# The inverse roots of q's and k's mean squares: one GpSimd power for a seed and three Newton steps on VectorE

## The chip, the cores and the metric

The kernel runs on one core of one Trainium2 chip. The metric is the device time of one execution in microseconds; of three runs of the kernel before, the median is 1034.91 us (1034.66 to 1037.26). The engines are named as in the profile: PE is TensorE (PEld its weight loads), DVE is VectorE, ACT is ScalarE, POOL is GpSimd, SP is SyncE.

## The reference

The input is 32 sequences of 256 tokens with 128 features. Each goes through four layers, each with a layer norm ahead of it and its input added behind it: windowed attention with 16 heads of 8 features ("A"), a feed-forward layer with weights and activations rounded in blocks of 16 to a four-bit grid ("F", chunk 0), single-head causal attention ("B"), and the feed-forward layer once more (chunk 1). The change touches the attention A, where q and k are normalised per head ahead of the scores:

```python
def rmsnorm(x, w):
    x = jnp.clip(x, -10000.0, 10000.0)
    rms = jnp.sqrt(jnp.maximum(jnp.mean(x * x, axis=-1, keepdims=True), EPS) + EPS)
    return x / rms * w            # the guard against non-finite values is left out here

q = rmsnorm(proj(wq_w, wq_b), qn_w)
k = rmsnorm(proj(wk_w, wk_b), kn_w)
```

For one sequence, each of the 128 partitions holds two tokens; with q and k and 16 heads that makes 2 x 2 x 16 = 64 mean squares on a partition, and 64 inverse roots to be found.

## The kernel before, in words

Every engine runs its own list of instructions in order; semaphores tie the lists together. The loop goes over 37 turns. In each turn up to five layers are under way on different sequences, each layer a fixed number of turns behind (`LAG_A1 = 0`, `LAG_A2 = 1`, `LAG_F = (2, 4)`, `LAG_B = 3`): attention A is cut into A1 (layer norm, projections, clip, squares, inverse roots, normalised q and k, values) and A2 (scores, softmax, values, output projection) one turn later. The order of the work within a turn is written out by hand for each engine, in a function called `turn`; an entry with `T1` belongs to the turn before and is finished in this one. All turns are unrolled.

The inverse roots are found in A1 in this way. ACT squares the clipped q and k (L559). DVE sums the squares of each head to `ms` (L791) and adds the epsilon, giving `ms_x` (L797). Then DVE makes a first guess from the bits of `ms_x` (`seed`, L802) and improves it in three Newton steps, each of three instructions (`newton_a` L809, `newton_b` L813, `newton_y` L817). These ten instructions of 128x64 stand one by one between other work in DVE's turn. At last POOL multiplies q and k with the roots (`qk_normed`, L438, tile `qk_n`). The progress of A1 on DVE is counted by one semaphore, `a1_vec`, with 13 steps a sequence.

POOL's turn ends with `h_scaled(T, 0)` (L421, tile f_hs), `h_quantised(T, 0, 0)` (L429, tile f_hq), `qk_normed(T)`, and `h_scaled(T, 1)`; the next turn's list begins with the second tile's `h_quantised` of chunk 0 and then the layer norms. The layer norms take an inverse root on POOL too, as a power with exponent -0.5 of two values on a partition (L388), ahead of it an addition (L386) and behind it a product (L390).

On PE the transposes of `qk_n` (L1064) are the second entry of the next turn; the transposes of `o_n` (L1238), the normalised output of A2, stand right behind them, then the output projection. DVE finishes `o_n` near the end of its turn with a predicated copy (L941) that guards against non-finite values.

Of the kernel before, what the change touches and what calls it, by code (L numbers as in the profile page):

```python
# [22 lines left out]
P = 128  # L23
QD = 32
LAG_A1, LAG_A2, LAG_F, LAG_B = 0, 1, (2, 4), 3
# [2 lines left out]
LN_EPS = 1e-5  # L28
RMS_EPS = 1e-5
CLIP = 10000.0  # L30
RSQRT_SEED = 0x5F3759DF
FP4_BLOCK = 16
FP4_TOP = 6.0
FP4_LEAST = 1e-12
# [58 lines left out]
def build(nc, x_dram, wq, bq, wk, bk, wv, bv, wo, bo, qn_w, kn_w, W_Q, W_K, W_V, w_gate, w_up, w_down, out_dram):  # L93
# [23 lines left out]
    with ExitStack() as ctx:  # L117
        def sb(name, shape, dt=F32):
            return ctx.enter_context(nc.sbuf_tensor(name, shape, dt))
# [4 lines left out]
        def sem(name):  # L124
# [51 lines left out]
        qk_sq = sb("qk_sq", [P, TILES, 2, D])  # L176
        NR = 2 * TILES * H
        ms, ms_x = sb("ms", [P, NR]), sb("ms_x", [P, NR])
        rs_y = sb("rs_y", [P, 4, NR])
        rs_a = sb("rs_a", [P, NR])  # L180
        rs_b = sb("rs_b", [P, NR])
        qk_n = sb("qk_n", [P, TILES, 2, D])
        v_win = sb("v_win", [P, NW, HP, 2, VW])

# [68 lines left out]
        ps_x = bank("ps_x")  # L253

        names = """x_ln_loaded x_res_loaded out_stored
            a_aggr a_ve a_rstd a_nb a_xn a_xt_ps a_xt qk_ps qk_clipped qk_sq a1_vec qk_n
            v_ps v_evac qk_t_ps q_t k_st s_half s_ps mx mx1 mx2 s_shift p pt_ps pt pv a2_vec o_t_ps o_t a_out y1
            b_vec b_aggr b_ve b_rstd b_nb b_xn b_kept b_xt_ps b_xt b_tv_ps b_tv b_s_ps b_bias b_p b_pt_ps b_pt b_out y3""".split()
        for c in range(2):
            names += [f"{n}_{c}" for n in """f_vec f_aggr f_ve f_rstd f_nb f_xn f_kept x_inv f_xs f_xlift f_xr f_xq f_xt_ps f_xt  # L260
                h_inv f_hs f_hlift f_hr f_hq f_gate f_up f_tanh f_g f_h f_ht_ps f_ht f_down y_out""".split()]

        A1_STEPS = "stats ms x y0 a0 b0 y1 a1 b1 y2 a2 b2 y3".split()
        A2_STEPS = "o_rs o_n o_bad o_ok".split()
        B_STEPS = "stats nm rs".split()
        F_STEPS = "stats x_amax x_short x_up h_amax h_short h_up".split()
# [66 lines left out]
        def _(pool):  # L333
# [5 lines left out]
            pool.memset(head_mask[:], 0.0).then_inc(setup_pool, 1)  # L339
            pool.memset(ln_eps[:], LN_EPS)  # L340
            pool.memset(ln_zero[:], 0.0)
            pool.memset(minus_half[:], -0.5).then_inc(setup_pool, 1)
            pool.wait_ge(setup_pool, 7)
            for m in (ident, identb):
# [81 lines left out]
            def h_quantised(T, c, i):  # L426
# [4 lines left out]
                                   h_short[:, c, i * FB:i * FB + FB].unsqueeze(2).to_broadcast([P, FB, FP4_BLOCK]),  # L431
                                   ALU.mult).then_inc(done[f"f_hq_{c}"], 1)

            def qk_normed(T):

                T.wait(done["a1_vec"], LAG_A1, len(A1_STEPS), A1_STEPS.index("y3") + 1)
                T.wait(done["qk_t_ps"], LAG_A1 + 1)
                pool.tensor_tensor(qk_n[:].rearrange("p i a (h d) -> p (i a h) d", d=HD),  # L438
                                   qk_c[:].rearrange("p i a (h d) -> p (i a h) d", d=HD),
                                   rs_y[:, 3].unsqueeze(2).to_broadcast([P, NR, HD]), ALU.mult  # L440
                                   ).then_inc(done["qk_n"], 1)

            def turn(T):
                T1 = T.later(1)
                if T1.on(LAG_F[0]): h_quantised(T1, 0, 1)
                if T.on(LAG_F[0]): f_rstd_nb(T, 0)
                if T.on(LAG_A1): a_rstd_nb(T)
                if T.on(LAG_F[0]): x_scaled(T, 0)
                if T.on(LAG_F[1]): f_rstd_nb(T, 1)
                if T.on(LAG_F[0]): x_quantised(T, 0)  # L450
                if T1.on(LAG_F[1]): h_quantised(T1, 1, 0)
                if T.on(LAG_F[1]): x_scaled(T, 1)
                if T.on(LAG_B): b_rstd_nb(T)
                if T.on(LAG_F[1]): x_quantised(T, 1)
                if T1.on(LAG_F[1]): h_quantised(T1, 1, 1)
                if T.on(LAG_F[0]): h_scaled(T, 0)
                if T.on(LAG_F[0]): h_quantised(T, 0, 0)
                if T.on(LAG_A1): qk_normed(T)
                if T.on(LAG_F[1]): h_scaled(T, 1)

# [182 lines left out]
        def _(dve):  # L643
# [150 lines left out]
            def ms_eps(T):  # L794

                a1_step(T, "ms")
                dve.tensor_scalar(ms_x[:], ms[:], RMS_EPS, 2 * RMS_EPS, ALU.add, ALU.max).then_inc(done["a1_vec"], 1)  # L797

            def seed(T):

                a1_step(T, "x")
                dve.tensor_scalar(rs_y[:, 0].bitcast(I32), ms_x[:].bitcast(I32), -0.5, float(RSQRT_SEED), ALU.mult, ALU.add  # L802
                                  ).then_inc(done["a1_vec"], 1)

            def newton_a(T, j):
                a1_step(T, f"y{j}")
                if j == 0:
                    T.wait(done["qk_n"], LAG_A1 + 1)
                dve.tensor_tensor(rs_a[:], rs_y[:, j], rs_y[:, j], ALU.mult).then_inc(done["a1_vec"], 1)  # L809

            def newton_b(T, j):
                a1_step(T, f"a{j}")
                dve.scalar_tensor_tensor(rs_b[:], rs_a[:], -0.5, ms_x[:], ALU.mult, ALU.mult).then_inc(done["a1_vec"], 1)  # L813

            def newton_y(T, j):
                a1_step(T, f"b{j}")
                dve.scalar_tensor_tensor(rs_y[:, j + 1], rs_b[:], 1.5, rs_y[:, j], ALU.add, ALU.mult  # L817
                                         ).then_inc(done["a1_vec"], 1)


            def x_max(T, c):
# [128 lines left out]
            def turn(T):  # L950
                T1 = T.later(1)
                if T1.on(LAG_F[1]): h_inverse(T1, 1)
                if T1.on(LAG_A2): a_residual(T1)
                if T.on(LAG_F[0]): f_stats(T, 0)
                if T1.on(LAG_B): b_residual(T1)
                if T.on(LAG_A1): a_stats(T)
                if T1.on(LAG_F[1]): h_up(T1, 1)
                if T.on(LAG_F[0]): x_max(T, 0)
                if T.on(LAG_F[0]): x_scales(T, 0)
                if T.on(LAG_F[0]): x_inverse(T, 0)  # L960
                if T1.on(LAG_F[0]): f_residual(T1, 0, 0)
                if T.on(LAG_F[1]): f_stats(T, 1)
                if T.on(LAG_F[0]): x_up(T, 0)
                if T.on(LAG_A2): smax(T, 0, 0)
                if T.on(LAG_F[0]): x_round(T, 0)
                if T.on(LAG_A2): smax_part1(T, 0, 0)
                if T.on(LAG_A2): smax(T, 0, 1)
                if T.on(LAG_A2): smax_part2(T, 0, 0)
                if T1.on(LAG_F[1]): h_round(T1, 1)
                if T.on(LAG_F[1]): x_max(T, 1)  # L970
                if T.on(LAG_A1): qk_clip(T)
                if T.on(LAG_F[1]): x_scales(T, 1)
                if T1.on(LAG_F[0]): f_residual(T1, 0, 1)
                if T.on(LAG_F[1]): x_inverse(T, 1)
                if T.on(LAG_B): b_stats(T)
                if T.on(LAG_F[0]): gate(T, 0, 0)
                if T.on(LAG_F[0]): h(T, 0, 0)
                if T.on(LAG_A2): smax_part1(T, 0, 1)
                if T.on(LAG_A2): smax_part2(T, 0, 1)
                if T.on(LAG_F[1]): x_up(T, 1)  # L980
                if T.on(LAG_F[1]): x_round(T, 1)
                if T.on(LAG_F[0]): gate(T, 0, 1)
                if T.on(LAG_F[0]): h(T, 0, 1)
                if T.on(LAG_A1): ms_sum(T)
                if T1.on(LAG_F[1]): f_residual(T1, 1, 0)
                if T.on(LAG_A1): ms_eps(T)
                if T.on(LAG_F[0]): h_max(T, 0)
                if T.on(LAG_A1): seed(T)
                if T.on(LAG_A1): newton_a(T, 0)
                if T.on(LAG_F[0]): h_scales(T, 0)  # L990
                if T.on(LAG_A1): newton_b(T, 0)
                if T.on(LAG_F[0]): h_inverse(T, 0)
                if T.on(LAG_A1): newton_y(T, 0)
                if T.on(LAG_F[1]): gate(T, 1, 0)
                if T.on(LAG_A2): smax(T, 1, 0)
                if T.on(LAG_A2): smax(T, 1, 1)
                if T.on(LAG_A2): smax_part1(T, 1, 0)
                if T.on(LAG_A1): newton_a(T, 1)
                if T.on(LAG_A2): smax_part2(T, 1, 0)
                if T.on(LAG_A2): smax_part1(T, 1, 1)  # L1000
                if T.on(LAG_A1): newton_b(T, 1)
                if T.on(LAG_F[1]): h(T, 1, 0)
                if T.on(LAG_A1): newton_y(T, 1)
                if T.on(LAG_A2): smax_part2(T, 1, 1)
                if T.on(LAG_F[0]): h_up(T, 0)
                if T.on(LAG_F[1]): gate(T, 1, 1)
                if T.on(LAG_A1): newton_a(T, 2)
                if T.on(LAG_F[0]): h_round(T, 0)
                if T.on(LAG_A1): newton_b(T, 2)
                if T.on(LAG_B): b_max(T)  # L1010
                if T.on(LAG_F[1]): h(T, 1, 1)
                if T.on(LAG_B): b_max_scaled(T)
                if T1.on(LAG_F[1]): f_residual(T1, 1, 1)
                if T.on(LAG_A1): newton_y(T, 2)
                if T.on(LAG_F[1]): h_max(T, 1)
                if T.on(LAG_A2): o_sums(T)
                if T.on(LAG_A2): o_normed(T)
                if T.on(LAG_F[1]): h_scales(T, 1)
                if T.on(LAG_A2): o_bad_found(T)
                if T.on(LAG_A2): o_guarded(T)  # L1020
                if T.on(LAG_B): b_sums(T)
# [302 lines left out]
```

## Time and profile before

| what | value |
|---|---|
| median of 3 runs | 1034.91 us |
| the profiled execution's own time | 1034.93 us |
| its span, first to last instruction | 1033.2 us |
| mean granted TensorE clock | 0.969 of full |
| busy: PE, DVE, ACT, POOL | 84%, 80%, 63%, 49% of the span |
| chain that ended last: PE, ACT, DVE, POOL | 62%, 14%, 10%, 2% |

Busy time is the sum of an engine's instructions; it says how full an engine is, not whether anything waits for it. The chain that ended last is followed back from the last instruction to what released each one; an engine's share in it says how much of the span hangs on that engine. In the table of stages each engine has its busy microseconds and, in brackets, its number of instructions, and PEclk is the granted clock of TensorE as a share of full speed. In the timeline the bracket at the end of a row is the idle time of the engine ahead of the instruction and the instruction that ended it.

### The profile page before, as it was taken

The page shows a single profiled execution, that of the slowest core. Times are in us where ns is not written, and L with a number is a line of the kernel's source. Part 1 is how long each engine was busy: PE and PEld are TensorE (multiplying, and loading weights), DVE is VectorE, ACT ScalarE, POOL GpSimd, SP SyncE. Part 2 cuts the span into 40 slices and gives each one's busy share as a digit, 9 for nine tenths or more (in the row PEclk, how much of TensorE's full clock was granted, in tenths as well). Part 3 has the DMA queues.
Part 4 walks back from the last instruction along what each step waited for, and adds up shares of the span by engine and source line. Part 5 has one row for each costly group of instructions (what it writes and reads, how often), then busy time and mean ns, then how long its engine had stood idle before and what let it go on. Part 6 is the DMA issues. An engine that isn't in the chain of part 4 may idle for free.

```text
span 1033.2 us, 33492 instructions
## 1 busy us (share of the span) xinstructions
PE 865.3 (84%) x12145; PEld 598.1 (58%) x12145; DVE 828.5 (80%) x2886; ACT 655.3 (63%) x1506; POOL 502.0 (49%) x902
## 2 busy tenths in 40 slices
PE   0577889999888888899989889989998888898654
PEld 0345556666666666666666666666666666665443
DVE  7346788898888888889888888888988888888642
ACT  0244676677767766667767766766777676765431
POOL 4112445455555554455555555545555555544431
PEclk9978999999999999999999999999999999999876
DMA  1000001100111101100011110111001110100000
GB/s 54 16 16 3 22 28 33 33 24 16 33 33 32 33 28 33 32 31 18 24 33 32 33 32 28 33 33 34 17 23 33 32 33 28 33 28 27 21 16 16
DMA packets 42916, 28.60 MB, mean 28 GB/s; under 512 B 3648, under 2 KB 42752, under 8 KB 42752
## 3 DMA queue, kind: packets, MB, share of 16 engines
q1 hardware_dynamic: 41808, 25.91, 8.2%
q8 instruction: 98, 1.61, 0.7%
q14 instruction: 66, 0.54, 0.2%
q10 hardware_dynamic: 944, 0.54, 0.2%
HBM read 9.66 MB, written 4.19 MB: 13 GB/s over the span
## 4 chain that ended last, share of the span: by engine, by line
PE 62%; ACT 14%; DVE 10%; issue 10%; POOL 2%; DMA 1%; SPq 1%; DVEq 0%; POOLq 0%; ACTq 0%
PE ps_s L1029 9%; PE ps_m L1029 9%; PE ps_g L1029 9%; PE ps_x L1029 7%; PE ps_u L1029 7%; PE ps_a L1029 7%; PE ps_pt L1107 6%; PE ps_x L1161 3%; ACT v_win L471 3%; ACT f_ht L471 3%; ACT k_st L548 2%; ACT f_hlift L501 2%; ACT a_xn L524 2%; PE ps_u L1154 1%; DVE f_bn L649 1%
## 5 line engine op out<-in xcount | busy, mean ns | idle before, releaser
L429 POOL TENSOR_TENSOR f_hq<-f_hr,h_short 128x352 f32<-128x352 f32 x128 | 100.7, 787 | 154.7 <-DVE f_hr L674 154.7
L421 POOL TENSOR_TENSOR f_hs<-f_h,h_inv 128x704 f32<-128x704 f32 x64 | 88.8, 1388 | 175.9 <-DVE h_inv L851 175.9
L1029 PE MATMUL ps_x<-wd_t,f_ht 128*128 128x128 f32 x768 | 120.4, 295 | 16.8 <-ACT f_ht L471 16.8
L1029 PEld LDWEIGHTS ps_x<-wd_t,f_ht 128*128 128x128 f32 x768 | 101.6, 197 | 45.9 <-ACT f_ht L471 26.0
L471 ACT ACTIVATE probs_t<-ps_pt 128x512 f32<-128x512 f32 x128 | 76.1, 595 | 63.1 <-PE ps_pt L1107 63.1
L1029 PE MATMUL ps_g<-wgu_t,f_xt 128*128 128x352 f32 x256 | 104.8, 491 | 2.3 <-ACT f_xt L471 0.5
L1029 PE MATMUL ps_u<-wgu_t,f_xt 128*128 128x352 f32 x256 | 98.9, 468 | 0.0
L496 ACT ACTIVATE probs<-ps_s 128x512 f32<-128x512 f32 x128 | 76.5, 598 | 27.3 <-PE ps_s L1029 25.7
L768 DVE TENSOR_REDUCE mx<-ps_s 128x8 f32<-128x512 f32 x128 | 84.5, 681 | 6.5 <-PE ps_s L1029 6.5
L1161 PE MATMUL ps_x<-ident,f_hq 128*128 128x128 f32 x384 | 69.1, 291 | 24.2 <-POOL f_hq L429 14.1
L471 ACT ACTIVATE f_ht<-ps_x 128x384 f32<-128x384 f32 x128 | 63.9, 499 | 34.2 <-PE ps_x L1161 31.4
L1107 PE MATMUL ps_pt<-ident,probs 128*128 128x128 f32 x512 | 79.9, 279 | 3.7 <-ACT probs_t L471 2.6
L1029 PE MATMUL ps_s<-mx,identb 128*128 128x512 bf16 x256 | 77.0, 383 | 4.1 <-DVE mx L779 4.0
L524 ACT ACTIVATE f_xn<-y_in,f_nb,f_rstd 128x128 f32<-128x128 f32 x128 | 56.2, 486 | 38.2 <-issue 27.9
L877 DVE SCALAR_TENSOR_TENSOR f_g<-f_tanh,ps_g 128x352 f32<-128x352 f32 x128 | 65.4, 511 | 17.7 <-ACT f_tanh L491 15.8
L1107 PEld LDWEIGHTS ps_pt<-ident,probs 128*128 128x128 f32 x512 | 58.0, 142 | 37.1 <-ACT probs L496 17.0
L1029 PE MATMUL ps_s<-k_st,q_t 32*32 32x256 f32 x2048 | 79.4, 378 | 0.0
L1161 PEld LDWEIGHTS ps_x<-ident,f_hq 128*128 128x128 f32 x384 | 45.5, 146 | 57.9 <-issue 39.8
L885 DVE TENSOR_TENSOR f_h<-f_g,ps_u 128x352 f32<-128x352 f32 x128 | 66.5, 519 | 8.0 <-PE ps_u L1029 1.8
L491 ACT ACTIVATE f_tanh<-ps_g 128x352 f32<-128x352 f32 x128 | 59.6, 466 | 20.2 <-PE ps_g L1029 17.3
L671 DVE SCALAR_TENSOR_TENSOR f_hu<-f_hlift,f_hs 128x704 f32<-128x704 bf16 x64 | 57.1, 891 | 10.4 <-ACT f_hlift L501 10.0
L1029 PEld LDWEIGHTS ps_g<-wgu_t,f_xt 128*128 128x128 f32 x256 | 41.7, 194 | 33.5 <-ACT f_xt L471 18.3
(184 smaller groups left out, 2232.8 us busy)
## 6 DMA issues: line engine op xcount, KB each, us to landing
f_res<-y_in SPq DMA_DIRECT2D x64, 128.0 KB, 2.0
x_ln<-in_L_attn_a_x_dram SPq DMA_DIRECT2D x32, 128.0 KB, 2.3
x_res<-in_L_attn_a_x_dram SPq DMA_DIRECT2D x32, 128.0 KB, 2.8
b_res<-y_out SPq DMA_DIRECT2D x32, 128.0 KB, 2.2
out_dram<-y_out SPq DMA_DIRECT2D x32, 128.0 KB, 1.8
ffn_raw<-in_L_ffn_w_down_dram ACTq DMA_DIRECT2D x1, 176.0 KB, 6.3
ffn_raw<-in_L_ffn_w_gate_dram ACTq DMA_DIRECT2D x2, 64.0 KB, 4.7
ffn_raw<-in_L_ffn_w_up_dram ACTq DMA_DIRECT2D x2, 64.0 KB, 5.5
```

What stands on the lines that cost most here:

```text
L421: pool.tensor_tensor(f_hs[:, c].rearrange("p (b k) -> p b k", k=FP4_BLOCK), f_h[:, c].rearrange("p i (b k) -> p (i b) k", k=FP4_BLOCK), h_ ...
L429: pool.tensor_tensor(f_hq[:, c, i, 0:FF].rearrange("p (b k) -> p b k", k=FP4_BLOCK), f_hr[:, c, i * FF:i * FF + FF].rearrange("p (b k) -> ...
L471: return act.activation(out, in_, ACT.Copy)
L491: act.activation(f_tanh[:, c, i], ps_g[:, 0:FF], ACT.Tanh).then_inc(done[f"f_tanh_{c}"], 1)
L496: act.activation(probs[:, i, b], ps_s[b][:], ACT.Exp).then_inc(done["p"], 1)
L524: z = act.activation(out[:, i], x[:, i], ACT.Identity, bias=nb[:, i:i + 1], scale=rstd[:, i:i + 1])
L768: dve.tensor_reduce(mx[:, i, b * 8:b * 8 + 8], ps_s[b][:].rearrange("p (a c) -> p a c", c=WIN), AX, ALU.max, negate=True).then_inc(done["m ...
L877: dve.scalar_tensor_tensor(f_g[:, c, i], f_tanh[:, c, i], 1.0, ps_g[:, 0:FF], ALU.add, ALU.mult).then_inc(done[f"f_g_{c}"], 1)
L885: dve.tensor_tensor(f_h[:, c, i], f_g[:, c, i], ps_u[:, 0:FF], ALU.mult).then_inc(done[f"f_h_{c}"], 1)
L1029: return pe.matmul(out, lhsT, rhs, start=start, stop=stop, skip_group_check=True)
L1107: z = pe.transpose(ps_pt[:, a * P:a * P + P], probs[:, i, r, a * P:a * P + P], ident[:])
L1161: z = pe.transpose(ps_x[:, k * P:k * P + P], f_hq[:, c, i, k * P:k * P + P], ident[:])
```

## The change

The seed and the nine Newton instructions leave DVE's list; `ms_x` stays. POOL gets one instruction more, a power of the 64 values of `ms_x` with a tile that holds -0.5, right ahead of `qk_normed`, which now waits for it by a semaphore of its own (`qk_rs`). `ms_eps` on DVE waits until the power of the sequence before has read `ms_x`. The semaphore `a1_vec` counts 3 steps instead of 13. One memset of the exponents is added ahead of the loop.

```diff
-        rs_y = sb("rs_y", [P, 4, NR])
-        rs_a = sb("rs_a", [P, NR])
-        rs_b = sb("rs_b", [P, NR])
+        qk_rs = sb("qk_rs", [P, NR])
+        qk_half = sb("qk_half", [P, NR])
...
-        A1_STEPS = "stats ms x y0 a0 b0 y1 a1 b1 y2 a2 b2 y3".split()
+        A1_STEPS = "stats ms x".split()
...
+            pool.memset(qk_half[:], -0.5)
...
+            def qk_rstd(T):
+                T.wait(done["a1_vec"], LAG_A1, len(A1_STEPS), A1_STEPS.index("x") + 1)
+                T.wait(done["qk_n"], LAG_A1 + 1)
+                pool.tensor_tensor(qk_rs[:], ms_x[:], qk_half[:], ALU.pow).then_inc(done["qk_rs"], 1)
+
             def qk_normed(T):
 
-                T.wait(done["a1_vec"], LAG_A1, len(A1_STEPS), A1_STEPS.index("y3") + 1)
+                T.wait(done["qk_rs"], LAG_A1)
                 T.wait(done["qk_t_ps"], LAG_A1 + 1)
...
-                                   rs_y[:, 3].unsqueeze(2).to_broadcast([P, NR, HD]), ALU.mult
+                                   qk_rs[:].unsqueeze(2).to_broadcast([P, NR, HD]), ALU.mult
...
                 if T.on(LAG_F[0]): h_quantised(T, 0, 0)
+                if T.on(LAG_A1): qk_rstd(T)
                 if T.on(LAG_A1): qk_normed(T)
                 if T.on(LAG_F[1]): h_scaled(T, 1)
...
             def ms_eps(T):
 
                 a1_step(T, "ms")
+                T.wait(done["qk_rs"], LAG_A1 + 1)
                 dve.tensor_scalar(ms_x[:], ms[:], RMS_EPS, 2 * RMS_EPS, ALU.add, ALU.max).then_inc(done["a1_vec"], 1)
-
-            def seed(T):
...
-            def newton_a(T, j):
...
-            def newton_b(T, j):
...
-            def newton_y(T, j):
...
```

The calls of `seed`, `newton_a`, `newton_b` and `newton_y` are taken out of DVE's turn; the order of what remains is as it was.

## Rows read from the trace of the kernel before

**Rows 1.** The page: busy time of each engine; then the chain that ended last, by engine.
```profile
PE 865.3 (84%) x12145; PEld 598.1 (58%) x12145; DVE 828.5 (80%) x2886; ACT 655.3 (63%) x1506; POOL 502.0 (49%) x902
...
PE 62%; ACT 14%; DVE 10%; issue 10%; POOL 2%; DMA 1%; SPq 1%; DVEq 0%; POOLq 0%; ACTq 0%
```

**Rows 2.** Timeline of POOL, one turn: start, duration (us), line, tiles [idle before, releaser].
```profile
487.55 0.79 POOL L429 TENSOR_TENSOR f_hq<-f_hr,h_short 128x352 f32<-128x352 f32 x1 [4.04 <-DVE f_hr L674]
489.05 1.08 POOL L438 TENSOR_TENSOR qk_n<-qk_c,rs_y 128x512 f32<-128x512 f32 x1 [0.71 <-DVE rs_y L817]
492.30 1.39 POOL L421 TENSOR_TENSOR f_hs<-f_h,h_inv 128x704 f32<-128x704 f32 x1 [2.18 <-DVE h_inv L851]
...
494.89 0.20 POOL L385 TENSOR_TENSOR f_nm<-ln_zero,f_mv 128x2 f32<-128x2 f32 x1 [0.46 <-DVE f_mv L654]
...
495.32 0.69 POOL L388 TENSOR_TENSOR f_rstd<-f_ve,minus_half 128x2 f32<-128x2 f32 x1
496.09 0.20 POOL L390 TENSOR_TENSOR f_nb<-f_nm,f_rstd 128x2 f32<-128x2 f32 x1
...
517.73 1.08 POOL L438 TENSOR_TENSOR qk_n<-qk_c,rs_y 128x512 f32<-128x512 f32 x1 [0.71 <-DVE rs_y L817]
```

**Rows 3.** Table of stages, two of one turn: PE, PEld, DVE, ACT, POOL; clock, DMA.
```profile
490.19:500.19 10.00, 7.52 (x116) 5.49 (x117) 7.47 (x33) 7.55 (x20) 6.49 (x14) 1.00 0.19 57
500.19:518.87 18.68, 18.44 (x264) 12.65 (x264) 17.55 (x57) 12.75 (x30) 8.91 (x14) 1.00 0.05 15
```

**Rows 4.** The chain of waits in order of time: start, us, what.
```profile
488.43 0.44 PE ps_pt L1107 x4
...
491.40 0.45 DVE o_n L941
...
491.90 0.44 PE ps_a L1238 x2
```

**Rows 5.** Groups of instructions on DVE: count, busy us, mean ns, idle before.
```profile
L809 DVE TENSOR_TENSOR rs_a<-rs_y 128x64 f32<-128x64 f32 x96 | 21.2, 221 | 1.2
L817 DVE SCALAR_TENSOR_TENSOR rs_y<-rs_b,rs_y 128x64 f32<-128x64 f32 x96 | 19.8, 206 | 0.3
L802 DVE TENSOR_SCALAR rs_y<-ms_x 128x64 int32<-128x64 int32 x32 | 5.9, 185 | 0.1
```

**Rows 6.** Timeline of DVE, same turn.
```profile
479.81 0.18 DVE L797 TENSOR_SCALAR ms_x<-ms 128x64 f32<-128x64 f32 x1
...
486.45 0.22 DVE L809 TENSOR_TENSOR rs_a<-rs_y 128x64 f32<-128x64 f32 x1
486.58 0.89 DVE L674 SCALAR_TENSOR_TENSOR f_hr<-f_hlift,f_hu 128x704 f32<-128x704 bf16 x1
```

**Rows 7.** Timeline of PE, same turn.
```profile
490.18 0.66 PE L1064 MATMUL ps_g<-ident,qk_n 128*128 128x128 f32 x4 [0.18 <-POOL qk_n L438]
491.90 0.44 PE L1238 MATMUL ps_a<-ident,o_n 128*128 128x128 f32 x2 [1.06 <-DVE o_n L941]
```

**Rows 8.** Groups of instructions on POOL.
```profile
L429 POOL TENSOR_TENSOR f_hq<-f_hr,h_short 128x352 f32<-128x352 f32 x128 | 100.7, 787 | 154.7 <-DVE f_hr L674 154.7
L421 POOL TENSOR_TENSOR f_hs<-f_h,h_inv 128x704 f32<-128x704 f32 x64 | 88.8, 1388 | 175.9 <-DVE h_inv L851 175.9
L388 POOL TENSOR_TENSOR b_rstd<-b_ve,minus_half 128x2 f32<-128x2 f32 x32 | 22.1, 691 | 2.5
L386 POOL TENSOR_TENSOR b_ve<-b_mv,ln_eps 128x2 f32<-128x2 f32 x32 | 6.3, 197 | 0.0
```

**Rows 9.** Table of stages, two of the drain.
```profile
956.00:959.00 3.00, 0.20 (x2) 0.23 (x3) 1.33 (x6) 0.88 (x2) 0.93 (x3) 1.00 0.00 0
960.00:966.00 6.00, 5.11 (x14) 3.31 (x15) 3.47 (x14) 2.07 (x6) 4.53 (x9) 0.50 0.06 22
```

**Rows 10.** Timeline of POOL and DVE, one of the first turns.
```profile
86.96 0.79 POOL L429 TENSOR_TENSOR f_hq<-f_hr,h_short 128x352 f32<-128x352 f32 x1 [2.76 <-DVE f_hr L674]
87.05 0.78 DVE L817 SCALAR_TENSOR_TENSOR rs_y<-rs_b,rs_y 128x64 f32<-128x64 f32 x1
```

More of the change, by code:

```diff
@@ L30 @@
 CLIP = 10000.0
-RSQRT_SEED = 0x5F3759DF
 FP4_BLOCK = 16
@@ L255, in build @@
         names = """x_ln_loaded x_res_loaded out_stored
-            a_aggr a_ve a_rstd a_nb a_xn a_xt_ps a_xt qk_ps qk_clipped qk_sq a1_vec qk_n
+            a_aggr a_ve a_rstd a_nb a_xn a_xt_ps a_xt qk_ps qk_clipped qk_sq a1_vec qk_rs qk_n
             v_ps v_evac qk_t_ps q_t k_st s_half s_ps mx mx1 mx2 s_shift p pt_ps pt pv a2_vec o_t_ps o_t a_out y1
@@ L796, in ms_eps @@
                 a1_step(T, "ms")
+                T.wait(done["qk_rs"], LAG_A1 + 1)
                 dve.tensor_scalar(ms_x[:], ms[:], RMS_EPS, 2 * RMS_EPS, ALU.add, ALU.max).then_inc(done["a1_vec"], 1)
-            def seed(T):
-                a1_step(T, "x")
-                dve.tensor_scalar(rs_y[:, 0].bitcast(I32), ms_x[:].bitcast(I32), -0.5, float(RSQRT_SEED), ALU.mult, ALU.add
-                                  ).then_inc(done["a1_vec"], 1)
-            def newton_a(T, j):
[L806 to L809, printed above, removed]
-            def newton_b(T, j):
-                a1_step(T, f"a{j}")
-                dve.scalar_tensor_tensor(rs_b[:], rs_a[:], -0.5, ms_x[:], ALU.mult, ALU.mult).then_inc(done["a1_vec"], 1)
-            def newton_y(T, j):
-                a1_step(T, f"b{j}")
-                dve.scalar_tensor_tensor(rs_y[:, j + 1], rs_b[:], 1.5, rs_y[:, j], ALU.add, ALU.mult
-                                         ).then_inc(done["a1_vec"], 1)
             def x_max(T, c):
@@ L987, in turn @@
                 if T.on(LAG_F[0]): h_max(T, 0)
-                if T.on(LAG_A1): seed(T)
-                if T.on(LAG_A1): newton_a(T, 0)
                 if T.on(LAG_F[0]): h_scales(T, 0)
-                if T.on(LAG_A1): newton_b(T, 0)
                 if T.on(LAG_F[0]): h_inverse(T, 0)
-                if T.on(LAG_A1): newton_y(T, 0)
                 if T.on(LAG_F[1]): gate(T, 1, 0)
@@ L997, in turn @@
                 if T.on(LAG_A2): smax_part1(T, 1, 0)
-                if T.on(LAG_A1): newton_a(T, 1)
                 if T.on(LAG_A2): smax_part2(T, 1, 0)
                 if T.on(LAG_A2): smax_part1(T, 1, 1)
-                if T.on(LAG_A1): newton_b(T, 1)
                 if T.on(LAG_F[1]): h(T, 1, 0)
-                if T.on(LAG_A1): newton_y(T, 1)
                 if T.on(LAG_A2): smax_part2(T, 1, 1)
@@ L1006, in turn @@
                 if T.on(LAG_F[1]): gate(T, 1, 1)
-                if T.on(LAG_A1): newton_a(T, 2)
                 if T.on(LAG_F[0]): h_round(T, 0)
-                if T.on(LAG_A1): newton_b(T, 2)
                 if T.on(LAG_B): b_max(T)
@@ L1013, in turn @@
                 if T1.on(LAG_F[1]): f_residual(T1, 1, 1)
-                if T.on(LAG_A1): newton_y(T, 2)
                 if T.on(LAG_F[1]): h_max(T, 1)
```

## The prediction

> **What bounds the kernel now.** I read the page first. TensorE (PE) is busy 84% of the span and carries 62% of the chain that ended last; VectorE (DVE) is busy 80% but carries 10% of that chain, GpSimd (POOL) 49% and 2% [rows 1]. So ten DVE instructions fewer are worth something only where DVE is waited for, and more time on POOL costs something only where POOL is. For that I took one steady turn of the loop apart. A turn takes 28.68 us: qk_n begins at 489.05 and again at 517.73 [rows 2]. The table of stages cuts the turn in two [rows 3]: from 500.19 to 518.87 PE is busy 18.44 of 18.68 us, at full clock, so it alone sets the pace there; in the ten microseconds before, no engine is full, and a chain of small waits goes round PE, DVE, ACT and POOL. The chain of waits names its start: DVE's last o_n instruction at 491.40, then PE's transpose of o_n at 491.90 [rows 4].
>
> **What is removed.** One seed (185 ns) and three Newton steps of three instructions, two of 221 ns (of the like rows one stands) and one of 206 ns, all 128x64 [rows 5]: 0.185 + 3 x 0.648 = 2.13 us of DVE time a turn, 68 us over 32 sequences. All of it lies at DVE's end of the stretch in which PE is full, so PE covers it: I cost the removal at 0 of the path. What becomes earlier is small: the rounding f_hr begins 0.13 us after the Newton instruction ahead of it [rows 6], so f_hr, and POOL's f_hq behind it, come at most 0.13 us earlier. Bounds: 0 to 0.13 x 32 = 4 us gained. Were the PE cover gone, all 68 us would count; nothing in the rows says that it goes.
>
> **What is added, and where.** One POOL power of 128x64, between f_hq of chunk 0 (tile 0) and qk_n. Its input ms_x is written at 479.81 [rows 6], but it can't use POOL's 4.04 us of idle time ahead of f_hq: it stands in POOL's order behind f_hq, which ends at 487.55 + 0.79 = 488.34 [rows 2]. Call its duration X. qk_n then waits for the power's own semaphore; between the small power of the layer norm and the product behind it, which wait the same way, 0.08 us pass (495.32 + 0.69 to 496.09) [rows 2]. qk_n takes 1.08 us [rows 2], and PE starts its transposes 0.05 us after qk_n's end (490.13 to 490.18) [rows 2, 7]. So PE starts them at 488.34 + X + 0.08 + 1.08 + 0.05 = 489.55 + X, where it is 490.18 now. They occupy PE for 0.44 us, as the four transposes of another tile do [rows 4], and behind them in PE's order stands the transpose of o_n. That one starts at 491.90 after 1.06 us in which PE waits for DVE [rows 7]. It is late by S = 489.55 + X + 0.44 - 491.90 = X - 1.91 us. Below X = 1.91 nothing is late; above it every microsecond of the power is a microsecond of every turn, since from that transpose on the small waits follow each other (o_n, the output projection, y_in, the layer norm) and the PE stretch comes behind them.
>
> Queued behind the power on POOL are qk_n, f_hs of chunk 1 (at 492.30 now), f_hq (tile 1) and f_nm (at 494.89 now). After qk_n, which ends at 489.50 + X, f_hs and f_hq need 1.39 + 0.79 us [rows 8], so f_nm can begin at 491.68 + X; with the whole turn late by S it would be due at 494.89 + X - 1.91 = 492.98 + X. POOL is 1.3 us early: its queue adds nothing to S. The new wait of ms_eps on the power of the sequence before is met a turn ahead.
>
> **How long is X?** The trace has no 128x64 power. Nearest rows [rows 8]: a POOL power of 128x2 takes 691 ns, an addition of the same shape 197 ns, and products of 352 and 704 elements 787 and 1388 ns, or 1.71 ns an element. The power's excess over the addition is 494 ns for two elements, and nothing shows whether it is paid once or per element.
> - Lower end, paid once: 0.691 + 62 x 0.00171 = 0.80 us.
> - Upper end, paid per element: 494 / 2 = 247 ns each, 0.197 + 62 x 0.00171 + 64 x 0.247 = 16.1 us.
> - Half paid once, half per element: 0.197 + 0.106 + 0.247 + 64 x 0.1235 = 8.5 us.
> I take 16.1 us. The nearest row is the power itself; the two-element addition shows that starting an instruction with two operands is within its 197 ns; what is left must be mostly the arithmetic of the power, and there are two elements of it. If the second element's power is worked out behind the first's, the price is per element. A part paid once, or elements that overlap, would bring X down, so I keep both ends.
>
> The Trainium skill (GPSIMD Engine Reference, "Elementwise — side-by-side cycle accounting") puts a two-input elementwise instruction on this engine at about 2.6 cycles an element, which at the 1.2 GHz that it gives is an estimate of 2.2 ns; the products here show 1.71 ns, and the 128x2 power is 494 ns over the addition. By that rule the sum would be that of the lower end, no change; the same page ("Performance pitfalls for Q7 kernels") warns of chains of dependent fp32 arithmetic, paid element by element, which speaks for the upper one.
>
> **The sum.** S = 16.1 - 1.9 = 14.2 us, in each of the 32 turns that read a qk_n: 454 us. To that comes TensorE's clock. Where PE waits long in the drain, it is busy 0.20 of 3.00 us, and then stands at 0.50 of full clock (1.2 in place of 2.4 GHz) for six microseconds in which it is busy 5.11 us [rows 9]. A PE that waits some 14 us in each turn will start again at half clock; six such microseconds do three microseconds' work less, of which the small waits hide a part (PE is busy 7.52 of the 10 us in question [rows 3]). Bounds 0 and 3 us a turn, I take the middle, 1.5 x 32 = 48 us. The span goes from 1033.2 to 1033.2 + 454 + 48 = 1535 us; the profiled execution is 1.7 us longer than its span (1034.93), and it equals the median of the runs (1034.91). Forecast: 1537 us.
>
> **Rivals.**
> - *Partly shared price.* Half of the excess paid once, X = 8.5: S = 6.6, 32 x 6.6 = 211 us, with the clock 48 us, 1294 us. For it: nothing excludes it, and the elements of a wide instruction can overlap where two can't. Between this and the lower end lies everything from 1050 us up: X = 4 gives S = 2.1, 67 us, 1102 us without the clock. Against: the products, which do overlap, do not have the 494 ns.
> - *Paid once: not slower.* X = 0.80, below 1.91: o_n stays the last event, qk_n ends at 489.50 + 0.80 = 490.30, where it is 490.13 now, and PE has 1.06 us of slack for that. 1035 us, or down to 1031 us if the earlier f_hr counts. It decides up to X = 1.91. For it: POOL is idle half the time, and the other POOL instructions pay 1.71 ns an element. Against: 494 ns over the addition at two elements.
> - *DVE and POOL shut each other out.* A Newton instruction with two SBUF operands that began at 87.05 took 0.78 us in place of its mean of 0.21 [rows 5, 10], and ended as POOL's f_hq ended that had begun at 86.96. While the power runs, DVE's predicated copy into o_n at 491.40 [rows 4], which also reads two SBUF operands, can be held so. It then starts at the power's end, 488.34 + X, if that is later than 491.40, so from X = 3.06; the transpose of o_n follows 0.50 us later and is late by X - 3.06, which is less than S. If it takes its turn ahead of qk_n, qk_n loses its 0.45 us: 14 us more, 1551 us. It can add a little, not decide.
> - *The removal counts.* If DVE were what sets the PE stretch after all, up to 2.13 us a turn come back, 68 us: 967 us with a cheap power. Rows 3 speak against it, since PE has 0.24 us idle there.
>
> **How the numbers follow.** Price mostly per element (X over 11): 0.47. Partly shared (X from 2 to 11): 0.34. Paid once or nearly, at no change: 0.12. Faster, with DVE's time partly coming back or f_hr's 4 us: 0.07. A measurement of this kernel tells about 0.3% (3 us) from no change. So slower has 0.81, same 0.12, faster 0.07. The first case runs from X = 11 without the clock (9.1 x 32 = 291, 1326 us) to X = 16.1 with 3 us of clock (1035 + 454 + 96 = 1585 us). The range takes in the second too, from X = 2.5 (S = 0.6, 19 us): 1054 to 1585 us. About 0.2 are left out, nearly all of them below.
>
> **What would show it.** The POOL group of the 128x64 power gives X at once: 16 us by my sum, below 1 us by the third. PE's transposes of qk_n should show a wait for POOL of about X - 0.6 us each turn, where it is 0.18 us now [rows 7]; their distance from turn to turn should be 28.68 + S; DVE's busy time should fall by 68 us with no gain from it; the granted clock, full in both stages now [rows 3], should fall after each wait. I am wrong if X is under 1.9 us, or if the turn grows by less than X - 1.9.

## The result and the profile after

The changed kernel takes 1362.17 us (median of 4 runs, 1360.82 to 1363.67), against 1034.79 us before (4 runs beside it): a ratio of 1.316, 95% interval 1.313 to 1.320. That is slower, and inside the stated range; the forecast of 1537 us is 175 us too high.

The page of the changed kernel: busy time, granted clock in 40 slices, the chain that ended last by engine, and two groups of instructions.

```profile
span 1361.6 us, 33236 instructions
...
PE 920.5 (68%) x12145; PEld 657.0 (48%) x12145; DVE 793.1 (58%) x2566; ACT 655.9 (48%) x1506; POOL 834.5 (61%) x935
...
PEclk9997778889888878998888889888878988888986
...
POOL 43%; issue 28%; PE 16%; DVE 7%; ACT 5%; DMA 1%; POOLq 0%; SPq 0%; DVEq 0%; ACTq 0%
...
L436 POOL TENSOR_TENSOR qk_rs<-ms_x,qk_half 128x64 f32<-128x64 f32 x32 | 337.5, 10548 | 18.1 <-DVE ms_x L803 18.1
L1039 PE MATMUL ps_g<-ident,qk_n 128*128 128x128 f32 x128 | 35.7, 433 | 310.8 <-POOL qk_n L442 310.8
```

What to see: the power takes 10.55 us, not 16.1 and not 0.80. POOL now heads the chain with 43%, where it had 2% [rows 1], and PE has lost 310.8 us waiting for qk_n. The granted clock, at nine tenths or more through the whole steady part before, is below that in most slices. POOL as a whole is still only 61% busy: it is not full, it is late at one place.

One steady turn, on POOL and then on PE and DVE (timeline: start, duration, line, tiles, idle time before and its releaser); [rows 2] and [rows 7] are the same entries before.

```profile
645.35 0.79 POOL L428 TENSOR_TENSOR f_hq<-f_hr,h_short 128x352 f32<-128x352 f32 x1 [4.48 <-DVE f_hr L679]
646.10 10.55 POOL L436 TENSOR_TENSOR qk_rs<-ms_x,qk_half 128x64 f32<-128x64 f32 x1
656.72 1.07 POOL L442 TENSOR_TENSOR qk_n<-qk_c,qk_rs 128x512 f32<-128x512 f32 x1
657.75 1.39 POOL L420 TENSOR_TENSOR f_hs<-f_h,h_inv 128x704 f32<-128x704 f32 x1
659.10 0.79 POOL L428 TENSOR_TENSOR f_hq<-f_hr,h_short 128x352 f32<-128x352 f32 x1
663.09 0.20 POOL L384 TENSOR_TENSOR f_nm<-ln_zero,f_mv 128x2 f32<-128x2 f32 x1 [3.21 <-DVE f_mv L659]
...
657.85 1.12 PE L1039 MATMUL ps_g<-ident,qk_n 128*128 128x128 f32 x4 [9.91 <-POOL qk_n L442]
658.76 0.64 PE L1213 MATMUL ps_a<-ident,o_n 128*128 128x128 f32 x2
...
649.27 0.44 DVE L926 COPY_PREDICATED o_n<-o_bad,zeros 128x256 f32<-128x256 uint8 x1
...
661.78 0.43 DVE L932 TENSOR_TENSOR y_in<-ps_a,x_res 128x256 f32<-128x256 f32 x1 [11.69 <-PE ps_a L1004]
```

The links are those that were forecast: f_hq ends at 646.14, the power runs, qk_n follows 0.07 us behind it, PE's transposes begin 0.06 us after qk_n, and the transpose of o_n comes right behind. PE now waits for POOL and no longer for o_n. Behind qk_n, POOL does f_hs and f_hq and then waits 3.21 us ahead of f_nm: its queue is early, as argued.

The table of stages of that turn (columns as in [rows 3]; the eighth is the granted clock):

```profile
646.14:657.85 11.71, 1.78 (x103) 1.42 (x102) 3.28 (x12) 1.40 (x5) 11.63 (x3) 0.79 0.19 58
657.85:661.78 3.93, 3.93 (x19) 3.87 (x20) 0.00 (x1) 1.46 (x5) 2.04 (x2) 0.50 0.00 0
661.78:666.17 4.39, 3.59 (x67) 2.80 (x67) 3.18 (x14) 3.12 (x9) 2.85 (x7) 0.84 0.02 6
666.17:685.77 19.60, 18.77 (x197) 12.30 (x196) 17.40 (x54) 14.32 (x31) 9.18 (x19) 1.00 0.02 8
```

During the wait the clock falls, and the 3.93 us of PE work behind it run at 0.50, that is 1.2 GHz. From qk_n to qk_n, sequences 5 to 31 (counted from 0), the mean turn was 28.77 us before and is 39.29 us now: 10.5 us more.

### The profile page after: what moved, and what is told of

It reads as the page before. It is cut to its first block, busy times and chain, and to the rows that moved or that the text cites. A ratio compares the mean times of both kernels' runs of the same rounds, so it can differ in the third digit from the quotient of the medians.

```text
span 1361.6 us, 33236 instructions
## 1 busy us (share of the span) xinstructions
PE 920.5 (68%) x12145; PEld 657.0 (48%) x12145; DVE 793.1 (58%) x2566; ACT 655.9 (48%) x1506; POOL 834.5 (61%) x935
## 4 chain that ended last, share of the span: by engine, by line
POOL 43%; issue 28%; PE 16%; DVE 7%; ACT 5%; DMA 1%; POOLq 0%; SPq 0%; DVEq 0%; ACTq 0%
POOL qk_rs L436 24%; POOL f_hq L428 4%; POOL f_hs L420 3%; PE ps_g L1039 3%; POOL qk_n L442 2%; PE ps_a L1004 2%; PE ps_m L1004 2%; PE ps_x L1136 2%; POOL f_rstd L387 2%; POOL f_xq L412 2%; ACT k_st L553 2%; POOL b_rstd L387 1%; PE ps_m L1201 1%; PE ps_s L1004 1%; POOL f_xs L403 1%
## 5 line engine op out<-in xcount | busy, mean ns | idle before, releaser
L436 POOL TENSOR_TENSOR qk_rs<-ms_x,qk_half 128x64 f32<-128x64 f32 x32 | 337.5, 10548 | 18.1 <-DVE ms_x L803 18.1
L1039 PE MATMUL ps_g<-ident,qk_n 128*128 128x128 f32 x128 | 35.7, 433 | 310.8 <-POOL qk_n L442 310.8
L932 DVE TENSOR_TENSOR y_in<-ps_a,x_res 128x256 f32<-128x256 f32 x32 | 13.6, 425 | 350.3 <-PE ps_a L1004 350.3
L476 ACT ACTIVATE o_t<-ps_a 128x256 f32<-128x256 f32 x32 | 12.3, 385 | 341.1 <-PE ps_a L1213 341.1
L1039 PEld LDWEIGHTS ps_g<-ident,qk_n 128*128 128x128 f32 x128 | 22.9, 216 | 314.6 <-POOL qk_n L442 314.6
L1136 PE MATMUL ps_x<-ident,f_hq 128*128 128x128 f32 x384 | 78.9, 323 | 26.5 <-POOL f_hq L428 14.5
L384 POOL TENSOR_TENSOR f_nm<-ln_zero,f_mv 128x2 f32<-128x2 f32 x64 | 14.4, 225 | 116.7 <-DVE f_mv L659 116.7
L1136 PEld LDWEIGHTS ps_x<-ident,f_hq 128*128 128x128 f32 x384 | 54.1, 165 | 60.9 <-issue 42.5
```

What stands on the lines that cost most here:

```text
L436: pool.tensor_tensor(qk_rs[:], ms_x[:], qk_half[:], ALU.pow).then_inc(done["qk_rs"], 1)
L476: return act.activation(out, in_, ACT.Copy)
L1039: z = pe.transpose(ps_g[:, a * L + i * P:a * L + i * P + P], qk_n[:, i, a], ident[:])
L1136: z = pe.transpose(ps_x[:, k * P:k * P + P], f_hq[:, c, i, k * P:k * P + P], ident[:])
```

## The experiments

Theory from this trace: of these 10.5 us, X - 1.91 = 10.55 - 1.91 = 8.64 us are the place of the power in POOL's order, some 2 us are PE's half clock behind the wait, and the removal of the Newton steps is worth next to nothing. Rivals: that POOL's added work counts wherever it stands; that the removal was a gain which the power hides; that POOL and DVE hold each other up.

**The change without the price of the power.**

```diff
-pool.tensor_tensor(qk_rs[:], ms_x[:], qk_half[:], ALU.pow).then_inc(done["qk_rs"], 1)
+pool.tensor_tensor(qk_rs[:], ms_x[:], qk_half[:], ALU.mult).then_inc(done["qk_rs"], 1)
```

> The changed kernel with the power replaced by a product of the same two tiles: the ten VectorE instructions stay removed, the wait and the place stay, only the price of the power goes (the roots are not computed). Theory: the whole loss is the price of the power; the product takes about 0.197 + 62 x 0.00171 = 0.30 us, so qk_n ends earlier than before and the turn is 28.68 - 0.14 us: 1034.8 - 0.14 x 32 = 1030 us, within 1029 to 1034. Rival, the removal was worth VectorE's 2.13 us a turn and was only hidden by the loss: about 967 us. Rival, the added waits (of ms_eps and of qk_n) cost by themselves: 1040 us or more.

Measured 1035.2 us (12 runs) beside 1037.6 us: ratio 0.997, interval 0.995 to 0.9997. That is 1 us above the stated range, but 2.4 us less than the kernel before beside it. In its trace PE waits for o_n again, as before the change, and not for POOL:

```profile
663.05 0.65 PE L1039 MATMUL ps_g<-ident,qk_n 128*128 128x128 f32 x4
664.94 0.44 PE L1213 MATMUL ps_a<-ident,o_n 128*128 128x128 f32 x2 [1.24 <-DVE o_n L926]
```

So the whole loss comes with the power's price: with a cheap instruction at the same place and with the same waits nothing is lost. Taking ten DVE instructions out of each turn and adding this one is worth 0.3% (about 3 us), not the 68 us of their durations. A cheaper inverse root on POOL at this place could bring no more than about that.

**The power added, nothing removed.** The kernel before, its Newton steps kept and used:

```diff
+            def qk_rstd(T):
...
+                pool.tensor_tensor(qk_rs[:], ms_x[:], qk_half[:], ALU.pow).then_inc(done["qk_rs"], 1)
             def qk_normed(T):
+                T.wait(done["qk_rs"], LAG_A1)
...
+                if T.on(LAG_A1): qk_rstd(T)
                 if T.on(LAG_A1): qk_normed(T)
...
+                T.wait(done["qk_rs"], LAG_A1 + 1)
                 dve.tensor_scalar(ms_x[:], ms[:], RMS_EPS, 2 * RMS_EPS, ALU.add, ALU.max).then_inc(done["a1_vec"], 1)
```

> The kernel before, with the Newton steps kept and used, plus the same power at the same place in GpSimd's order, its result read by nobody but waited for by qk_n. Theory without exclusion: the cost is the power's place alone, 1362 plus the 0.14 us a turn that the removal gave, 1366 us (1362 to 1370). Theory with exclusion of VectorE's instructions with two SBUF operands by a running GpSimd instruction: the last Newton instruction, which now begins 0.4 us into the power, is held until its end, and the maximum of h, o_rs, o_n and its guard (3.0 us) come behind it; the transpose of o_n is then late by about 1.1 us more a turn: about 1400 us, and the group of the last Newton instruction shows up to 10 us.

Measured 1360.04 us (ratio 1.313, 1.308 to 1.317): the changed kernel's time again. The first theory's 1366 us allowed for 4 us from the removal; they are not seen here. The theory with exclusion falls: the last Newton instruction ran while the power did, in 0.21 us as without it [rows 5].

```profile
644.77 10.54 POOL L440 TENSOR_TENSOR qk_rs<-ms_x,qk_half 128x64 f32<-128x64 f32 x1
...
645.23 0.21 DVE L828 SCALAR_TENSOR_TENSOR rs_y<-rs_b,rs_y 128x64 f32<-128x64 f32 x1
```

**TensorE kept busy in the wait.**

```diff
+WARM = 14
...
-                T.wait(done["qk_n"], LAG_A2)
                 T.wait(done["f_g_0"], LAG_F[0] + 1, TILES)
                 T.wait(done["f_g_1"], LAG_F[1] + 1, TILES)
+                for n in range(WARM):
+                    mm(ps_g[:, 0:FF], ident[:], wgu_t[:, 0])
+                T.wait(done["qk_n"], LAG_A2)
```

> The changed kernel with 14 matmuls of 128x352 more on TensorE in each turn, ahead of the wait for qk_n (some 8.3 us of the 9.9 us that TensorE idles there; they write a bank that the transposes overwrite). Theory: about 1.8 us a turn of the loss are TensorE's half clock after the wait (0.47 us in the transposes of qk_n, 1.34 us from the transpose of o_n to y_in), so the time falls by 1.8 x 30 = 54 us less a few us in the first turns, where there is less idle time: 1305 to 1320 us, granted clock near 1. Rival, these 1.8 us are waits on other engines: no change, 1362 us, or slower by what the matmuls add.

Measured 1305.06 us (ratio 1.259, 1.255 to 1.264), 57 us less than the changed kernel, with more work done. The same stage in the table of stages of this kernel, then the transposes in its timeline:

```profile
673.94:676.07 2.13, 2.10 (x18) 1.86 (x18) 0.00 (x1) 0.94 (x3) 2.04 (x2) 1.00 0.00 0
```

```profile
673.94 0.66 PE L1042 MATMUL ps_g<-ident,qk_n 128*128 128x128 f32 x4 [1.42 <-POOL qk_n L443]
674.44 0.38 PE L1216 MATMUL ps_a<-ident,o_n 128*128 128x128 f32 x2
```

From the transposes of qk_n to y_in it takes 2.13 us at full clock, where the changed kernel takes 3.93. The mean turn is 37.18 us: 8.41 more than before, where X - 1.91 is 8.64, and 2.11 less than with the half clock. So of the 10.5 us 8.41 are the power's place and 2.11 are TensorE's clock.

**One operand in place of two.** In the changed kernel f_nb, one of POOL's small layer-norm products, takes 0.89 us where it took 0.20 [rows 2]; a DVE rounding instruction (f_hu) runs from 0.03 us ahead of its start to 0.06 us ahead of its end.

```diff
-                lifted(f_hu[:, c], f_hs[:, c], f_hlift[:, c]).then_inc(done[f"f_vec_{c}"], 1)
+                if c:
+                    dve.tensor_scalar(f_hu[:, c], f_hlift[:, c], FP4_HALVES, 0.0, ALU.max, ALU.add
+                                      ).then_inc(done[f"f_vec_{c}"], 1)
+                else:
+                    lifted(f_hu[:, c], f_hs[:, c], f_hlift[:, c]).then_inc(done[f"f_vec_{c}"], 1)
```

> The changed kernel with the first rounding instruction of chunk 1 (f_hu) reading one SBUF operand in place of two (it leaves out the addition of f_hs, so the rounded values are not those of the reference). Theory: f_hu now starts while GpSimd's layer norm of chunk 0 is at f_nb and holds it for 0.69 us on the path, because both want a second SBUF operand; with one operand f_nb takes 0.20 us and a turn is 0.69 us shorter: 1362 - 0.69 x 30 = 1341 us. Rival, f_nb's 0.89 us have another cause: f_nb stays at 0.89 us and the time at 1362, but for what a shorter f_hu gives (up to 0.4 us off the path).

Measured 1359.31 us (ratio 1.311, 1.306 to 1.316): no change. The timeline of the changed kernel, then the same of this one:

```profile
664.26 0.86 DVE L676 SCALAR_TENSOR_TENSOR f_hu<-f_hlift,f_hs 128x704 f32<-128x704 bf16 x1
664.29 0.89 POOL L389 TENSOR_TENSOR f_nb<-f_nm,f_rstd 128x2 f32<-128x2 f32 x1
```

```profile
663.78 0.50 DVE L852 TENSOR_SCALAR f_hu<-f_hlift 128x704 f32<-128x704 bf16 x1
663.81 0.52 POOL L389 TENSOR_TENSOR f_nb<-f_nm,f_rstd 128x2 f32<-128x2 f32 x1
```

Both theories miss. f_nb lasts as long as f_hu runs, and beside an instruction with one operand it does so too; with the hold 0.37 us shorter the mean turn is 39.22 us, where it was 39.29. So f_nb follows f_hu's length, and this hold does not set the time. My count of 0.69 us a turn for it was wrong.

**The price by size.** Four instructions in place of one:

```diff
-pool.tensor_tensor(qk_rs[:], ms_x[:], qk_half[:], ALU.pow).then_inc(done["qk_rs"], 1)
+o = 0
+for n in (4, 8, 16, 36):
+    z = pool.tensor_tensor(qk_rs[:, o:o + n], ms_x[:, o:o + n], qk_half[:, o:o + n], ALU.pow)
+    o += n
+z.then_inc(done["qk_rs"], 1)
```

> The changed kernel with the power cut into four instructions, of 4, 8, 16 and 36 of the 64 values, one behind the other at the same place. Theory, a price per element and a small one per instruction: through 691 ns for 2 elements and 10.55 us for 64 goes a line of 0.376 us plus 0.159 us an element; so the groups show 1.01, 1.65, 2.92 and 6.10 us, in sum 11.7 us, 1.13 us a turn more than the one instruction: 1362 + 1.13 x 32 = 1398 us. Rival, a price per block of elements or one that falls for wide instructions: the points leave the line, for instance 4 and 8 values at the price of 16.

```profile
L438 POOL TENSOR_TENSOR qk_rs<-ms_x,qk_half 128x36 f32<-128x36 f32 x32 | 195.9, 6123 | 0.0
L438 POOL TENSOR_TENSOR qk_rs<-ms_x,qk_half 128x16 f32<-128x16 f32 x32 | 92.9, 2904 | 0.0
L438 POOL TENSOR_TENSOR qk_rs<-ms_x,qk_half 128x8 f32<-128x8 f32 x32 | 52.4, 1637 | 0.0
...
L438 POOL TENSOR_TENSOR qk_rs<-ms_x,qk_half 128x4 f32<-128x4 f32 x32 | 32.3, 1008 | 17.4 <-DVE ms_x L807 17.4
```

The means (the number behind the busy time, in ns) lie within 25 ns of the line 0.376 + 0.159 n us. The time is 1403.64 us (ratio 1.355, 1.349 to 1.361), 41 us more for three instructions more a turn, where 36 us were expected. So the power's price is 0.159 us an element and 0.376 us an instruction.

**The power ahead of f_hq.**

```diff
-                if T.on(LAG_F[0]): h_quantised(T, 0, 0)
                 if T.on(LAG_A1): qk_rstd(T)
                 if T.on(LAG_A1): qk_normed(T)
+                if T.on(LAG_F[0]): h_quantised(T, 0, 0)
```

> The changed kernel with the power and qk_n moved ahead of f_hq of chunk 0 in GpSimd's order, into the 4.5 us in which GpSimd waits there. Theory: what costs is where the power ends, not that GpSimd works 10.55 us more a turn. It can start behind f_hs instead of behind f_hq, qk_n ends some 5.2 us earlier, and the transpose of o_n is late by about 3.4 us a turn: 1030 + 3.4 x 32 = 1139 us at full clock, up to 1197 us if TensorE still falls to half clock (1.8 us a turn). Rival, GpSimd's added time counts wherever it stands, because f_hq is then late instead: about 1362 us.

Measured 1210.15 us (ratio 1.168, 1.162 to 1.173). The power, then PE's transposes behind it:

```profile
605.57 10.55 POOL L436 TENSOR_TENSOR qk_rs<-ms_x,qk_half 128x64 f32<-128x64 f32 x1
...
617.32 1.11 PE L1039 MATMUL ps_g<-ident,qk_n 128*128 128x128 f32 x4 [4.65 <-POOL qk_n L442]
```

The same work on POOL at another place saves 152 us, so it is the place that costs. It is 13 us above the upper end that I gave; 6 of them are the base, which I took at 1030 us where the kernel before took 1035.84 beside it. The turn, 34.14 us in the mean, has the half clock behind PE's wait of 4.65 us.

**The power in two gaps**, 15 values ahead of f_hs and 49 behind it:

```diff
-            def qk_rstd(T):
+            def qk_rstd(T, a, b):
...
+                if T.on(LAG_A1): qk_rstd(T, 0, 15)
                 if T.on(LAG_F[0]): h_scaled(T, 0)
+                if T.on(LAG_A1): qk_rstd(T, 15, NR)
+                if T.on(LAG_A1): qk_normed(T)
                 if T.on(LAG_F[0]): h_quantised(T, 0, 0)
-                if T.on(LAG_A1): qk_rstd(T)
-                if T.on(LAG_A1): qk_normed(T)
```

> The changed kernel with the power in two instructions: 15 values ahead of f_hs of chunk 0, 49 values and qk_n between f_hs and f_hq. Theory: 2.8 us more are hidden in GpSimd's gaps, less 0.4 us for the second instruction and what f_hs loses; qk_n ends about 2.2 us too late a turn: 1030 + 2.2 x 32 = 1100 us at full clock, up to 1160 us with the half clock. Rival, f_hs is on the path there (its successor on ScalarE waits for it): no better than with the unsplit power ahead of f_hq.

Measured 1164.97 us (ratio 1.124, 1.119 to 1.129), 5 us above the upper end, no more than what the base of 1030 us was too low. Whether the 65 us above the 1100 us of the full clock are the clock or f_hs, the same kernel with 5 matmuls ahead of PE's wait decides (added as the 14 were, with WARM = 5):

> The kernel with the power in two of GpSimd's gaps, and 5 matmuls of 128x352 (3.0 us) on TensorE ahead of its wait for qk_n, which was 3.5 us. Theory: with the power in the gaps the turn was 32.55 us where the lateness of qk_n explains some 31 us; the rest is TensorE's half clock, which this takes away: 31 us a turn, about 1110 us, granted clock near 1. Rival, the rest is f_hs, held up by the first piece of the power: no change, 1165 us.

Measured 1112.87 us (ratio 1.072, 1.070 to 1.075), turn 30.87 us where it was 32.55: 52 of the 65 us were the clock. The table of stages over 940 us of the kernel with two gaps, then of this one (the granted clock stands behind the last bracket):

```profile
60.00:1000.00 940.00, 785.10 (x10825) 558.02 (x10826) 674.24 (x2205) 571.27 (x1316) 731.66 (x808) 0.91 0.08 25
```

```profile
60.00:1000.00 940.00, 869.61 (x11751) 594.04 (x11750) 713.78 (x2323) 600.79 (x1386) 774.40 (x845) 0.99 0.09 26
```

This is the best kernel with all 64 powers that I ran, and it is 7% slower than the one before.

**Nine values and sixteen.** The power over a part of the values, the rest of the roots left at one (0:9 here, 0:16 in the second):

```diff
+            pool.memset(qk_rs[:], 1.0)
...
-pool.tensor_tensor(qk_rs[:], ms_x[:], qk_half[:], ALU.pow).then_inc(done["qk_rs"], 1)
+pool.tensor_tensor(qk_rs[:, 0:9], ms_x[:, 0:9], qk_half[:, 0:9], ALU.pow).then_inc(done["qk_rs"], 1)
```

> The changed kernel with the power taken of 9 of the 64 values only (the other 55 roots are left at one). Theory: by the line the power takes 0.376 + 9 x 0.159 = 1.81 us, just under the 1.91 us up to which TensorE has other things to wait for, so nothing is lost: 1030 to 1035 us, as with the product. Rival, every microsecond of a power at that place is lost from the first: 1030 + 1.5 x 32 = 1078 us.

Measured 1042.92 us (10 runs) beside 1035.84 us: ratio 1.005, interval 1.002 to 1.008. The rival's 1078 us falls. The power takes 1.79 us, PE's transposes of qk_n end just ahead of o_n, and the mean turn of the execution with the trace is 28.75 us, no longer than before:

```profile
665.12 0.66 PE L1040 MATMUL ps_g<-ident,qk_n 128*128 128x128 f32 x4 [1.15 <-POOL qk_n L443]
665.35 0.44 DVE L927 COPY_PREDICATED o_n<-o_bad,zeros 128x256 f32<-128x256 uint8 x1
665.85 0.44 PE L1214 MATMUL ps_a<-ident,o_n 128*128 128x128 f32 x2
```

But the theory's 1030 to 1035 us is missed by 8 us. The execution with the trace took 1037.5 us and eight of the ten more than 1041, so this trace does not show where they are lost. It stays open.

> The changed kernel with the power taken of 16 of the 64 values (the other 48 roots are left at one): 0.376 + 16 x 0.159 = 2.92 us. First theory, the lateness is the power less 1.91 us: 1.0 us a turn, 1035 + 32 = 1067 us at full clock. Second, TensorE's four transposes take 0.73 us when they have been waited for, not 0.44, as with nine values, so the power less 1.62 us: 1.3 us a turn, 1035 + 42 = 1077 us. If a wait of TensorE of 2.3 us already brings the half clock, up to 2.1 us a turn more: 1144 us.

Measured 1098.47 us (ratio 1.058, 1.055 to 1.060). Two neighbouring turns:

```profile
647.99 0.66 PE L1040 MATMUL ps_g<-ident,qk_n 128*128 128x128 f32 x4 [2.28 <-POOL qk_n L443]
648.48 0.38 PE L1214 MATMUL ps_a<-ident,o_n 128*128 128x128 f32 x2
...
678.11 1.12 PE L1040 MATMUL ps_g<-ident,qk_n 128*128 128x128 f32 x4 [2.26 <-POOL qk_n L443]
679.02 0.64 PE L1214 MATMUL ps_a<-ident,o_n 128*128 128x128 f32 x2
```

At full clock the transposes take 0.49 us until the next begin, so the second theory (0.73 us) falls; I had read a wait for o_n as occupancy. The shortest turns are 29.5 us, 0.9 more than the 28.6 of the kernel with the product, which fits 2.90 - 1.91 = 1.0. Other turns are 31.8 us: after the same wait of 2.3 us PE came back at full clock in some turns and at half in others. Of the 26 turns from sequence 5 on, 10 take 29.5 us and 13 take 31.3 to 31.8.

## Why the prediction was right, and where it was not

- *The place of the power and the slack of 1.91 us*: right. With X = 10.55 the formula gives S = 8.64 us, the kernel at full clock lost 8.41 us a turn; nine values (1.79 us) lengthened no turn of the trace, sixteen did. PE's forecast wait, X - 0.6, would be 9.95 us and was 9.91.
- *The size of X*: this is the step that failed. I took the whole excess of the 128x2 power, 494 ns, as paid per element and wrote 16.1 us; the line through the sizes gives 0.157 us of excess an element (0.159 less the product's 0.002), 0.315 us for two, and the other 0.18 us is paid once. That is 5.5 us a turn, 178 us of the 32 turns and so the 175 us by which the forecast was high. By my own division (X over 11, X from 2 to 11) it was the second case (chance 0.34) that came, near its upper end, and not the one that I called likeliest. The argument that starting an instruction lies within the addition's 197 ns was the fault: a power has a part per instruction of its own.
- *The rest of the sum*: with X = 10.55 it reads 1033.2 + 32 x 8.64 + 48 + 1.7 = 1359 us. That this lies within 3 us of the measured time is luck in part, as two errors of opposite sign stand in it. With TensorE kept busy the kernel lost 270 us, where 32 x 8.64 is 276: a steady turn lost 0.23 us less than S, and the first ones can lose less still (in the changed kernel the distance from the first qk_n to the second grew by 6.2 us). And the half clock costs 57 us, not 48: 2.1 us in a steady turn where I took 1.5 between 0 and 3.
- *The removal at nothing*: right; 3 us of the forecast 0 to 4 with the product, none seen with the power. But the fall of DVE's busy time was 35.4 us (828.5 to 793.1), not 68. In the timeline f_hr begins 0.13 us after a Newton instruction that lasts 0.22 us [rows 6], so durations added up count time twice. The page's busy time counts such time once, and is not the sum of the durations: those of DVE's groups add up to 964 us before, where the page has 828.5.
- *POOL's queue*: right. At full clock, with TensorE kept busy, f_nm waited 1.40 us for its input, where 1.3 were forecast; in the changed kernel it waited 3.21, as PE's stretch ahead of y_in is 1.80 us longer at half clock.
- *The rival of the hold between DVE and POOL*: it fell for the power. The predicated copy took its 0.44 us in the middle of the power (649.27 in the turn shown, where the power runs from 646.10 to 656.65), and in the kernel with both, a Newton instruction its 0.21 us. What held that instruction beside f_hq [rows 10] was not seen beside the power.
- *The rule cited*: the Trainium skill (GPSIMD Engine Reference, "Elementwise — side-by-side cycle accounting") gives about 2.6 cycles an element for a two-input instruction. The trace disagrees for the power, and the measurement decides: at the 1.2 GHz that the Trainium skill gives there the measured 0.159 us an element are an estimate of 191 cycles. The Trainium skill's warning of dependent fp32 chains (same page, "Performance pitfalls for Q7 kernels") is of a price per element too, at 4 cycles an element of the chain; no run here shows what makes up the power's price.

## What to carry to other kernels

Price an operation from two sizes before moving it: one size can't say what is paid once and what per element, and here the two readings lay 15 us apart. Read the gain of a removal from the engine that is waited for, and the loss of an addition from where its result comes to stand against the next thing waited for: 1.8 us lengthened no turn of the trace and cost 0.5% in all, 10.5 us cost 8.4 us a turn. And when a wait grows, add the clock that TensorE comes back with, or fill the wait.

## What the runs showed of the hardware

- A GpSimd power of 128 x n fp32 values took 0.376 + 0.159 n us, within 25 ns, from 2 to 64 values; in the changed kernel each of the 32 took 10.54 or 10.55 us.
- While it ran, DVE instructions with two SBUF operands were not slowed: a predicated copy took 0.44 us, a Newton instruction 0.21 us. Beside a DVE rounding instruction, a small GpSimd product lasted as long as that instruction did, 0.89 us for two operands and 0.52 us for one.
- Matmuls whose results are thrown away, put in a wait of 9.9 us, made the kernel 57 us faster: the stage behind the wait took 2.13 us at full clock where it took 3.93 at half.
